# Turning the exponentials of the unit ahead behind the products with V, instead of right behind the scores

### Which function is being tuned?

```python
q = x @ w_q.T; k = x @ w_k.T; v = x @ w_v.T
mem_out = _retrieve(q, memories, memory_norms)      # 4 memories of 256 x 256
scores = jnp.einsum('bhqd,bhkd->bhqk', qh, kh) * hd ** (-0.5)   # 16 heads of 16
scores = jnp.where(causal, scores, jnp.float32(-1000000000.0))
attn = jax.nn.softmax(scores, axis=-1)
out = jnp.einsum('bhqk,bhkd->bhqd', attn, vh)
g = jax.nn.sigmoid(gate)
return (g * mem_out + (1.0 - g) * local_out) @ w_o.T
```

### What was edited?

`turn_p` moves from behind the scores and the first jobs to the end of the unit, behind `values`. No instruction is added or removed, and the lists of the other engines stay as they are.

```diff
                     if n == 1:
                         rel_job(b)
-                    if n or not first:
-                        turn_p(U - 1, (n - 1) % UNITS)
                     if n == 1 and not first:
                         turn_o(b - 1, 0)
...
                         values(b, u, n - 2)
                     elif not first:
                         values(b - 1, 1 - u, n + UNITS - 2)
+                    if n or not first:
+                        turn_p(U - 1, (n - 1) % UNITS)
```

### What does the profiler show before the change?

The page is one execution under the profiler, slowest core; times in us unless marked ns, Lnnn a source line. Parts: engine busy times, 40 slices in busy tenths (PEclk is TensorE's granted clock), DMA queues, the critical chain, the costliest instruction groups (busy, mean ns, idle before and its releaser), DMA issues.

```text
span 733.6 us, 11994 instructions
## 1 busy us (share of the span) xinstructions
PE 549.1 (75%) x3762; PEld 415.4 (57%) x3797; DVE 439.4 (60%) x1387; ACT 292.1 (40%) x681; POOL 338.9 (46%) x386
## 2 busy tenths in 40 slices
PE   3655999996537989989899898999875069997100
PEld 3643999973335664756557474666543049996000
DVE  5993354534437585776868687677564036654098
ACT  3751233430225563646546464656541013443000
POOL 5105777505743506046555760423347715777500
PEclk9976699998857999999999999999995579999555
DMA  9992487633555958575766936170213357772398
GB/s 354 371 308 82 130 245 232 209 136 86 123 135 131 313 157 257 194 198 186 182 222 166 276 127 159 56 184 37 75 56 112 136 181 216 246 246 107 129 421 331
DMA packets 78522, 137.76 MB, mean 188 GB/s; under 512 B 8144, under 2 KB 63760, under 8 KB 76560
## 3 DMA queue, kind: packets, MB, share of 16 engines
q1 hardware_dynamic: 63120, 89.60, 39.5%
q0 software_dynamic: 15360, 47.65, 20.1%
HBM read 69.77 MB, written 67.45 MB: 187 GB/s over the span
## 4 chain that ended last, share of the span: by engine, by line
PE 34%; DVE 25%; POOL 19%; issue 11%; DMA 8%; ACT 3%; SPq 0%; POOLq 0%; ACTq 0%; DVEq 0%
PE bank L1687 8%; POOL xg L508 5%; POOL table L486 5%; POOL comb L522 4%; POOL ytab L549 4%; PE bank L1556 4%; PE bank L1543 4%; PE bank L1492 3%; PE bank L1475 3%; PE bank L1533 2%; DVE negmax L1109 2%; DMA comb<-yslot,slot 2%; DMA ytab<-ysb,IDX 2%; PE bank L1640 2%; PE bank L1466 2%
## 5 line engine op out<-in xcount | busy, mean ns | idle before, releaser
L749 ACT ACTIVATE Pr<-bank,negmax 128x128 f32<-128x128 f32 (+1 forms) x256 | 90.6, 422 | 155.6 <-DVE negmax L1109 155.4
L522 POOL DMA_INDIRECT comb<-yslot,slot x96 | 92.8, 967 | 51.4 <-issue 28.2
L486 POOL DMA_INDIRECT table<-xg,slot x84 | 84.2, 1002 | 47.3 <-issue 28.5
L508 POOL DMA_INDIRECT xg<-xtab,IDX x64 | 61.1, 955 | 58.3 <-DVE IDX L1006 39.1
L549 POOL DMA_INDIRECT ytab<-ysb,IDX x64 | 62.0, 968 | 39.9 <-DVE IDX L1019 21.0
L1109 DVE TENSOR_REDUCE negmax<-bank 128x2 f32<-128x512 f32 (+1 forms) x96 | 65.8, 686 | 23.9 <-PE bank L1536 16.9
L1543 PE MATMUL bank<-ident,Pr 128*128 128x128 f32 x384 | 61.0, 283 | 20.0 <-ACT Pr L749 18.6
L1492 PE MATMUL bank<-wdn,comb 128*128 (+1 forms) x256 | 63.0, 389 | 6.1 <-DVE ysb L1051 4.6
L1687 PE MATMUL bank<-mems,rest_sigma 128*128 128x512 f32 x128 | 65.0, 633 | 2.4 <-ACT V L776 2.4
L1475 PE MATMUL bank<-wup,xdT 128*128 (+1 forms) x512 | 64.3, 282 | 0.0
L1475 PEld LDWEIGHTS bank<-wup,xdT 128*128 128x128 f32 x512 | 63.5, 202 | 0.0
(11 more groups left out here) (280 smaller groups left out, 1064.6 us busy)
## 6 DMA issues: line engine op xcount, KB each, us to landing
ytab<-zrow SPq DMA_DIRECT2D x16, 768.0 KB
table<-zrow SPq DMA_DIRECT2D x8, 1316.0 KB, 12.7
xg<-table SPq DMA_DIRECT2D x16, 658.0 KB, 4.6
yslot<-ysb SPq DMA_DIRECT2D x16, 512.0 KB, 3.6
thirds<-part SPq DMA_DIRECT2D x16, 384.0 KB, 3.0
rows<-ytab SPq DMA_DIRECT2D x8, 768.0 KB, 9.4
wup<-w_up SPq DMA_DIRECT2D x1, 4096.0 KB, 18.0
rows<-thirds SPq DMA_DIRECT2D x8, 384.0 KB, 4.9
```

The lines of the kernel that those rows point to most:

```text
L486: g.indirect_dma_start(out=table[:, :], out_offset=bass.IndirectOffsetOnAxis(slot[:, t, k:k + 1], 0), in_=rows_, in_offset=None).then_inc( ...
L508: g.indirect_dma_start(out=xg[gi % 2][:, e, 0:C + E], out_offset=None, in_=xtab[:, :], in_offset=bass.IndirectOffsetOnAxis(IDX[:, n:n + 1] ...
L522: g.indirect_dma_start(out=comb[:, t, k, :], out_offset=None, in_=yslot[:, :], in_offset=bass.IndirectOffsetOnAxis(slot[:, 2 * b + t, k:k ...
L749: last = a.activation(Pr[n % 2][:, w * i:w * i + w], bank[n % 2][:, w * i:w * i + w], ACT.Exp, bias=negmax[n % 2][:, i:i + 1])
```

### How long did it take before?

| what | before |
|---|---|
| median of 3 runs | 735.21 us (733.79 to 735.25) |
| time of the profiled execution | 735.79 us |
| span in the profile | 733.6 us |
| TensorE matmul busy | 549.1 us (75%) |
| VectorE busy | 439.4 us (60%) |
| ScalarE busy | 292.1 us (40%) |
| GpSimd busy | 338.9 us (46%) |
| TensorE busy, 422 to 466 us (44 us, one body) | 39.97 us, granted clock 0.96 |
| VectorE and ScalarE busy in the same 44 us | 32.87 and 23.89 us |

### Faster or slower?

Change in run time: +3.7%.

The kernel took 760.8 us (median of 5 runs, 760.36 to 765.77) against 735.21 us before (733.36 to 735.73): 25.6 us slower, a ratio of 1.0371 with a 95% interval of 1.0348 to 1.0393. The prediction of 747 us had the direction right. Its forecast of 12 us more was less than half of the measured 25.6 us, and 760.8 us lies above its range of 739 to 756 us.

A forecast was written before the change was run, and what follows sets the result against it. It took TensorE as nearly full in attention (39.97 of 44 us a body), so stalls there move the end; 4.9 + 2.5 + 2.0 + 4.2 = 13.6 us, taken as 12 for overlap, gave 747 us, range 739 to 756.

The forecast's parts named there:

- the late copies as its way: Attention units: transposes now end a unit, so ScalarE's copy of them and every copy behind start one step later.
- seven of 0.7 us: Ahead of unit 2's query projection: TensorE stands about 0.7 us for the copy of x, 7 x 0.7 = 4.9 us.
- little of the old wait comes back: Mostly unit 7: little of TensorE's 13.2 us wait for exponentials returns, as the first memory product waits for V's copy.
- The forecast's way to a faster kernel: Jobs fill the wait for exponentials: over half of 13.2 us back, 729 us; faster by over 0.2% had chance 0.10.
- 13.6 us of new waits: Attention: query projections 4.9, unit 1's output transposes 2.5, unit 11's products with V 2.0, VectorE's later work 4.2 us.
- 1.6 us for overlap: Attention: some new waits overlap with stalls already there, so 12 us was taken instead of 13.6 us.
- the price of one late copy: Per body: about 0.7 us at unit 2's query projection, 0.35 at unit 1's output transposes, 0.25 at unit 11's products.
- the price of the stretch in which VectorE sets the pace: Units 3 to 6: most new stalls hide, but query work starts some 0.4 us later, key work 0.3; 6 x 0.7 = 4.2 us.
- the low clock: TensorE's clock at its lower level in attention: the prediction's sum had no term for it.

### Why was the prediction right in direction and wrong in size?

**The main cause.** The change made the kernel 25.6 us slower (735.21 to 760.8 us) because ScalarE's list kept its old order. In each unit ScalarE copies the transposed exponentials first and then what the jobs need, and V's copy comes behind the exponentials of unit 6. With the transposes at the end of TensorE's unit, each job's copy came late by them, and TensorE waited; and the first memory product, now ahead of the transposes, waited for V instead of their waiting for the exponentials. With the jobs' copies put ahead of the transposes' copy, and nothing else altered, the changed kernel took 741.24 us; with V's copy put ahead of unit 6's exponentials, 744.89 us; with both, 721.11 us, faster than the kernel before. So the new place of the transposes cost its 25.6 us only together with ScalarE's old order. How much of the 14.5 us under the kernel before is owed to the new place was not tried: V's copy ahead with the transposes in their old place gave 731.82 us, and the jobs' copies ahead with the old place were not run.

**Right: the direction, and the late copies as its way.** The prediction said that the copies behind the transposes' copy come late and TensorE stands ahead of the jobs. The trace shows it, with a wait of 0.84 us ahead of six query projections and 0.54 us ahead of the first body's, where the forecast had seven of 0.7 us. That these sums lie close (5.6 and 4.9 us) is in part luck, as the first point below tells.

**Right: little of the old wait comes back.** The prediction said that the first memory product can't start earlier, as V's copy lies behind the same exponentials. Before, the transposes of a middle body (2 to 5 of 0 to 7) waited 2.1 to 2.2 us and the memory product 0.41 us more:

```profile
449.97 0.66 PE L1543 MATMUL bank<-ident,Pr 128*128 128x128 f32 x4 [2.16 <-ACT Pr L749]
```

After, the product waits 2.04 us and the transposes are still to be done. The forecast's way to a faster kernel, jobs filling that time, needed V's copy moved: with it ahead of unit 6's exponentials, 15.9 us came back.

**Wrong: the size, 12 us for 25.6.** The forecast added up 13.6 us of new waits and took off 1.6 us for overlap. Three of its terms failed: the price of one late copy, the price of the stretch in which VectorE sets the pace, and the low clock, which it put at nothing. They can be laid beside the profiled executions, where the stretch of attention grew by 29.96 us, 22.1 us of it in waits that the trace names:

- The waits for x, the output and, in unit 11, the transposed exponentials: the sum gave 0.7 + 0.35 + 0.25 = 1.3 us a body, 9.4 us in all (0.7 us of it ahead of the first memory product). From the first memory product of a body to the next query projection, a body at full clock grew from 20.42 to 22.81 us, 2.4 us. The trace lists waits of 0.84 us ahead of the query projection, 0.58 us ahead of the output transposes and 0.36 us ahead of the products of unit 11, but against the pace without a wait the three start 1.0, 0.7 and 0.5 us late, for instructions on TensorE start before the one ahead has ended, and a wait breaks that overlap. The forecast had set the full 0.34 us of the scores against the two copies; in the trace the copies begin only when the transposes have ended, 0.20 us after the scores have started (402.54 and 402.34 us). All the stretches of this kind, up to the transposes of `mix`, the input of the output projection, and without the step from the first to the second memory product, grew by 17.3 us.
- "In units 3 to 6 VectorE's list sets the pace, and most of the new stalls hide there" holds only where VectorE is that full. From the transposes of `mix` to the first memory product, four middle bodies grew by 0.73 to 0.79 us, as forecast (0.7), though TensorE had waits there of 0.84 and 1.08 us (0.22 and 0.55 before). In such a body VectorE was busy for 16.4 of 17.5 us before. Body 6 adds up no routed rows, and VectorE was busy there for 10.9 of 14.1 us; it grew by 3.1 us (14.08 to 17.18 us), and body 7 by 1.3 us. The forecast gave six bodies the price of a middle one; this term was 4.2 us and measured 7.7 us.
- The low clock was not in the sum. The eight steps from the first to the second memory product took 30.55 us before and 35.46 us after, 4.9 us more, as five bodies instead of three had a stretch at the lower level and one of them a longer one. With V's copy first and its wait gone, seven of the eight steps took 3.20 to 3.32 us.
- The 1.6 us taken off for overlap "with stalls that are there already" had no row behind it. TensorE was 39.97 us busy of a 44 us body, and in a middle body there was no stall outside units 3 to 7 to overlap with.

Measured, the first three are 17.3 + 7.7 + 4.9 = 29.9 us, the whole growth between the marks, beside 9.4 + 4.2 + 0 = 13.6 us in the forecast. The profiled run was 5.0 us over the median, and why is open: a larger share of the low clock would do it, but the mean granted clock of the five runs doesn't bear that out (0.890 in the profiled one, 0.884 to 0.896 in the others), and these others have no trace.

**What the low clock needs is not settled.** After the change, a wait of 2.04 us for V was followed by a low stretch in two middle bodies and not in a third (426.20 us: granted clock 1.00; 471.53 us: 0.65). Before, waits of 2.10 to 2.16 us and 0.41 us were followed by one in two middle bodies of four, and with V's copy ahead and the transposes in their old place, waits of 2.09 to 2.16 us in one of four. With the change and V's copy ahead, a stretch at granted clock 0.50 began at some 256.2 us, behind waits of only 0.35 and 0.50 us. The Trainium skill, on the page "TensorE: Matmul & The Clock Gate", section "A second HAM failure mode: psum-queue depth-cycling", tells of a kernel in which frequent short idle times between groups of matmuls let the clock swing between its two levels. The trace agrees, with low stretches behind single waits of 2.0 us and, at 256.2 us, behind the two short ones; these runs don't tell which idle times do it.

### What carries over to other kernels?

When work moves on one engine, move what belongs to it in the lists of the engines that follow: an engine that works its list in order, and meets a late copy first, holds back every copy behind it, ready or not (here a copy whose input was ready at 401.3 us began at 403.03). Before moving a wait, look at what the next instruction waits for; if both hang on one exponential, the wait only changes its name, and here the early copy of V alone gave 15.9 of the 25.6 us back. Price each stall by how much later the next instruction starts, not by the idle time listed (1.0 us for 0.84 here), and in the bodies where VectorE is less full as well as in the middle ones, and count a wait of about 2 us on TensorE with the slower stretch that can come after it (1.6 us here).

### What did the runs show of the hardware that was not expected?

A wait of 2.0 us on TensorE had a price of up to 3.6 us: the wait, and 1.6 us more in the step behind it (4.86 instead of 3.28 us, granted clock 0.65 over that step). With equal waits, some bodies paid the 1.6 us and some did not. Two waits of 0.92 to 0.98 and 0.41 us in the same place, with a set of transposes between them, left the step at 3.23 us in each of four middle bodies.

Four transposes behind the scores took 0.60 us and let the next instructions start after 0.44 us; behind the products with V they took 0.66 us and 0.49 us.
